# Local attention scores in three column groups of 32, and the edge products as one block-diagonal product

## The diff under test

The local scores of a pair go to three column groups of 32, with two tiles of 126 windows each, and are turned by two transposes. The tanh is taken shift by shift in all chunks. The bands are 126 wide; the columns that reach into the next tile are laid side by side in a tile of their own, one transpose for a batch turns them, and one product of 320 columns with a block diagonal of the rows of x adds the five edges. GpSimd builds this block diagonal from rows that eight new loads bring. In SyncE's order the loads of bvc, wproj, scalec and projb move behind the rows of x, the bias table and the new loads. The order of sums on VectorE and of warming products on TensorE changes.

```diff
+VW = 32
+PAIR = 2 * P
+NX = (NT - 1) * WIN
...
-        v9 = sb("v9", [128, WIN, C])
+        v9 = sb("v9", [128, WIN, VW])
...
-        aw = sb("aw", [P, 2 * NT, GROUPS_T * WIN])
+        aw = sb("aw", [P, 2 * NT, P])
         awT = sb("awT", [P, 2, NT, P])
-        awE = sb("awE", [P, 2, NT - 1, P])
+        awE = sb("awE", [P, 2, P])
+        aw_next = sb("aw_next", [P, 2, NT * WIN])
+        x_next = sb("x_next", [NX, B, C])
+        xE = sb("xE", [P, B, NT, C])
+        own = sb("own", [NX, 2, NT // 2])
...
-            sp.dma_start(bvc[:, :], col(qkv_b[2 * C:3 * C])).then_inc(attw_in, 16)
-            sp.dma_start(wproj[:, :], proj_w).then_inc(attw_in, 16)
-            sp.dma_start(scalec[:, :], bass.AP(scale.tensor, 0, [[0, 128], [1, 1]])).then_inc(foldw_in, 16)
-            sp.dma_start(projb[:, 0, :], bass.AP(proj_b.tensor, 0, [[0, P], [1, C]])).then_inc(foldw_in, 16)
...
             sp.wait_ge(pad_set, 2)
             for b in range(B):
                 j, hf = b // 2, b % 2
...
             sp.dma_start(table_ext.ap()[LEAD + TABLE:EXT], rtable[0:rest]).then_inc(ext_out, 16)
+            for b in range(B):
+                for first, row, n in ((1, 0, 3), (2, 3, 2)):
+                    sp.dma_start(x_next[WIN * row:WIN * (row + n), b, :],
+                                 bass.AP(xrow.tensor, (b * L + first * P) * C, [[PAIR * C, n], [C, WIN], [1, C]])
+                                 ).then_inc(xnext_in, 16)
+            sp.dma_start(bvc[:, :], col(qkv_b[2 * C:3 * C])).then_inc(attw_in, 16)
+            sp.dma_start(wproj[:, :], proj_w).then_inc(attw_in, 16)
+            sp.dma_start(scalec[:, :], bass.AP(scale.tensor, 0, [[0, 128], [1, 1]])).then_inc(foldw_in, 16)
+            sp.dma_start(projb[:, 0, :], bass.AP(proj_b.tensor, 0, [[0, P], [1, C]])).then_inc(foldw_in, 16)
...
+            nc.gpsimd.memset(xE[:, :, :, :], 0.0).then_inc(mask_step, 1)
+            nc.gpsimd.memset(own[:, :, :], 1.0).then_inc(mask_step, 1)
+            pool.wait_ge(mask_step, 5)
+            for odd in range(2):
+                row0 = odd * WIN * (NT // 2)
+                t = own[:, odd, :]
+                nc.gpsimd.affine_select(out=t, in_=t, compare_op=ALU.is_ge, fill=0.0, base=-row0,
+                                        pattern=[[-WIN, NT // 2]], channel_multiplier=1).then_inc(mask_step, 1)
+                pool.wait_ge(mask_step, 6 + 2 * odd)
+                nc.gpsimd.affine_select(out=t, in_=t, compare_op=ALU.is_ge, fill=0.0, base=row0 + WIN - 1,
+                                        pattern=[[WIN, NT // 2]], channel_multiplier=-1).then_inc(mask_step, 1)
+                pool.wait_ge(mask_step, 7 + 2 * odd)
+            pool.wait_ge(xnext_in, 2 * B * 16)
+            for b in range(B):
+                nc.gpsimd.tensor_tensor(xE[0:NX, b, :, :].rearrange("p (m k) c -> p m k c", k=2),
+                                        x_next[:, b, :].unsqueeze(1).unsqueeze(2).to_broadcast([NX, NT // 2, 2, C]),
+                                        own[:, :, :].rearrange("p k m -> p m k").unsqueeze(3)
+                                        .to_broadcast([NX, NT // 2, 2, C]), ALU.mult).then_inc(xE_set, 1)
...
+                e = es[:, j, :, :].rearrange("p (u b) r -> p b u r", b=2)[:, h, :, :]
+                groups = P // WIN
                 nc.vector.tensor_tensor(
                     aw[:, :, :].rearrange("p (u b) (g r) -> p b u g r", b=2, r=WIN)[:, h, :, :, :],
-                    es[:, j, :, :].rearrange("p (u b) r -> p b u r", b=2)[:, h, :, :].unsqueeze(2)
-                    .to_broadcast([P, NT, GROUPS_T, WIN]),
-                    band[:, :, :].unsqueeze(1).to_broadcast([P, NT, GROUPS_T, WIN]), ALU.mult).then_inc(aw_done, 1)
+                    e.unsqueeze(2).to_broadcast([P, NT, groups, WIN]),
+                    band[:, 0:groups, :].unsqueeze(1).to_broadcast([P, NT, groups, WIN]), ALU.mult)
+                nc.vector.tensor_tensor(
+                    aw_next[EDGE:P, h, :].rearrange("p (u r) -> p u r", r=WIN), e[EDGE:P],
+                    band[EDGE:P, groups, :].unsqueeze(1).to_broadcast([NE, NT, WIN]), ALU.mult).then_inc(aw_done, 1)
...
             add_chunk(1)
             add_chunk(2)
             add_chunk(3)
-            add_chunk(4, 0)
             window_softmax(0)
-            add_chunk(4, 1)
             window_weights(0)
             window_sums(0)
             window_weights(1)
             nc.vector.memset(pr[:, :, NW:NP], 0.0).then_inc(edge_set, 1)
-            add_chunk(4, 2)
-            add_chunk(5, 0, 1)
+            add_chunk(4)
             first_rows(0)
             first_moments(0, 1)
-            add_chunk(5, 2)
+            add_chunk(5, 0)
             weights()
             first_normalize()
+            add_chunk(5, 1, 2)
             weights_out()
...
-                for r0, r1 in ((0, RC),) if k < WHOLE else ((r, r + 1) for r in range(lo, hi)):
-                    act.wait_ge(sum_dve, RC * k + r1)
-                    t = ts[:, k % TS, r0:r1, :]
+                for r in range(lo, hi):
+                    act.wait_ge(sum_dve, RC * k + r + 1)
+                    t = ts[:, k % TS, r, :]
                     nc.scalar.activation(t, t, ACT.Tanh).then_inc(tanh_w, 1)
...
-                nc.scalar.activation(frow[:, :], ps[:, 2 * j, 0:HALF], ACT.Copy).then_inc(f_copied, 1)
+                nc.scalar.activation(frow[0:3 * VW, 0:PAIR], ps[0:3 * VW, 2 * j, 0:PAIR], ACT.Copy).then_inc(f_copied, 1)
...
-                nc.scalar.activation(awE[0:TAIL, n, 0:4, EDGE:P], ps[0:TAIL, t, HALF:HALF + 4 * NE]
-                                     .rearrange("p (i n) -> p i n", n=NE), ACT.Copy)
-                nc.scalar.activation(awE[0:TAIL, n, 4, EDGE:P], ps[0:TAIL, t + 1, HALF:HALF + NE],
-                                     ACT.Copy).then_inc(awT_ev, 1)
+                nc.scalar.activation(awE[0:NX, n, EDGE:P], ps[0:NX, t, HALF:HALF + NE], ACT.Copy).then_inc(awT_ev, 1)
...
-            tanhs(3, 0, 2)
+            tanhs(3, 0, 1)
             window_exp(0)
-            tanhs(3, 2, 3)
+            tanhs(3, 1, 3)
...
-                    if r == 0 or k >= WHOLE:
-                        pe.wait_ge(tanh_w, tanhs_until(k, r))
-                    for h in range(2):
-                        c0 = HALF * h + TAIL - res
-                        ins = mm(ps[C * h:C * h + C, 2 * j, 0:HALF], v9[:, res, :], ts[:, k % TS, r, c0:c0 + HALF],
+                    pe.wait_ge(tanh_w, tanhs_until(k, r))
+                    for g in range(3):
+                        c0 = PAIR * g + TAIL - res
+                        ins = mm(ps[VW * g:VW * g + VW, 2 * j, 0:PAIR], v9[:, res, :], ts[:, k % TS, r, c0:c0 + PAIR],
                                  start=res == 0, stop=res == WIN - 1)
...
-                for i in range(NT // 2):
-                    ins = tp(ps[0:P, 4, 128 * i:128 * i + 128], frow[:, P * i:P * i + P], ident[:, :])
+                for i in range(2):
+                    ins = tp(ps[0:P, 4, 3 * VW * i:3 * VW * i + 3 * VW], frow[0:3 * VW, P * i:P * i + P],
+                             ident[0:3 * VW, 0:3 * VW])
...
-                    return 4 * (i % 3) + 2 * (i // 3) + hf
+                    return 2 * (3 * (i % 2) + i // 2) + hf
 
                 for i in range(NT):
                     tp(ps[0:P, t + i // 3, P * (i % 3):P * (i % 3) + P], aw[:, tile(i), 0:P], ident[0:P, 0:P])
 
-                for i in range(NT - 1):
-                    o = ps[0:TAIL, t + i // 4, HALF + NE * (i % 4):HALF + NE * (i % 4) + NE]
-                    ins = tp(o, aw[EDGE:P, tile(i), P:P + TAIL], ident[EDGE:P, EDGE:P])
-                ins.then_inc(awT_mm, 1)
+                tp(ps[0:NX, t, HALF:HALF + NE], aw_next[EDGE:P, hf, 0:NX], ident[EDGE:P, EDGE:P]).then_inc(awT_mm, 1)
...
-                    last = i == NT - 1
-                    ins = mm(ps[0:P, OUT[b], C * i:C * i + C], awT[:, hf, i, :], xr[0:P, j, i, hf, :], start=True,
-                             stop=last)
-                    if not last:
-                        ins = mm(ps[0:P, OUT[b], C * i:C * i + C], awE[:, hf, i, :], xr[0:P, j, i + 1, hf, :],
-                                 start=False, stop=True)
-                ins.then_inc(tok_mm, 1)
+                    mm(ps[0:P, OUT[b], C * i:C * i + C], awT[:, hf, i, :], xr[0:P, j, i, hf, :], start=i == 0,
+                       stop=False)
+                pe.wait_ge(xE_set, b + 1)
+                mm(ps[0:P, OUT[b], 0:(NT - 1) * C], awE[:, hf, :], xE[:, b, 0:NT - 1, :].rearrange("p i c -> p (i c)"),
+                   start=False, stop=True).then_inc(tok_mm, 1)
...
-            stay_warm(1, 4)
+            stay_warm(1, 2)
             window_scores(0)
+            stay_warm(1, 1)
             weights()
             window_scores(1)
+            stay_warm(1, 1)
             window_scores(2)
             window_rows(0)
+            stay_warm(1, 2)
             window_scores(3)
             window_up(0)
             window_up(1)
```

(14 more changed lines are left out.)

## What the kernel has to compute

```python
WIN = 9                                    # n_w = 750 - 9 + 1 = 742
x_win = x[:, idx]                          # [4, 742, 9, 64]
x_ctr = x[:, WIN // 2:WIN // 2 + n_w]
key = jnp.einsum('nwsc,cu->nwsu', x_win, W_key)
qry = jnp.einsum('nwc,cu->nwu', x_ctr, W_qry)
score = jnp.einsum('nwsu,u->nws', jnp.tanh(qry[:, :, None, :] + key + b), v)
weight = jax.nn.softmax(score, axis=2)
out = jnp.einsum('nwsc,nws->nwc', x_win, weight)
...
h = out
h = h + attention(layernorm(h))            # q, k, v, relative bias, softmax, projection, layernorm
h = h + experts(layernorm(h))              # 8 experts, the two best of each row
```

## The kernel as it stood

| What | Value |
| --- | --- |
| time of three runs | 216.8 us median (214.24 to 218.44) |
| time of the profiled execution | 215.77 us |
| its span in the profile | 214.0 us |
| TensorE matmul busy | 194.3 us (91%) |
| VectorE busy | 124.8 us (58%) |
| ScalarE busy | 122.8 us (57%) |
| GpSimd busy | 63.3 us (30%) |
| share of TensorE in the chain that ended last | 76% |
| sums of queries and keys (L346, VectorE) | 18, 946 ns each |
| score products (L1050, TensorE) | 72 records, 12.6 us busy |

### Its profile

The page is one execution under the profiler, slowest core; times in us unless marked ns, Lnnn a source line. Parts: engine busy times, 40 slices in busy tenths (PEclk is TensorE's granted clock), DMA queues, the critical chain, the costliest instruction groups (busy, mean ns, idle before and its releaser), DMA issues.

```text
span 214.0 us, 3483 instructions
## 1 busy us (share of the span) xinstructions
PE 194.3 (91%) x1155; PEld 110.4 (52%) x1155; DVE 124.8 (58%) x385; ACT 122.8 (57%) x240; POOL 63.3 (30%) x84
## 2 busy tenths in 40 slices
PE   6998998799979999999998799997999999999961
PEld 6544494488554647474664365434434543444321
DVE  4597877756765428664739747756932383323440
ACT  0586682535766774757573873856535595464610
POOL 3000003041199003420241143276250323323540
PEclk9999999999999999999999999999669999999995
DMA  4234165000000000000000058076000590195101
GB/s 122 53 71 82 18 178 100 3 0 2 0 3 0 0 3 2 2 0 3 0 0 2 5 124 170 2 171 124 0 0 0 123 210 1 42 198 94 36 0 36
DMA packets 16899, 10.58 MB, mean 49 GB/s; under 512 B 11188, under 2 KB 16500, under 8 KB 16882
## 3 DMA queue, kind: packets, MB, share of 16 engines
q1 hardware_dynamic: 16402, 10.34, 22.6%
q10 hardware_dynamic: 480, 0.03, 0.2%
HBM read 9.51 MB, written 0.86 MB: 48 GB/s over the span
## 4 chain that ended last, share of the span: by engine, by line
PE 76%; DVE 9%; ACT 4%; issue 3%; POOL 2%; DMA 2%; ACTq 1%; POOLq 0%; DVEq 0%
PE ps L1326 14%; PE ps L1334 10%; PE ps L1218 8%; PE ps L1245 7%; PE ps L1230 7%; PE ps L1050 5%; PE ps L1342 3%; PE ps L1102 3%; PE ps L1161 3%; PE ps L1257 2%; PE ps L1282 2%; PE ps L1105 2%; DMA tokb<-in_L_tok_b 2%; PE ps L1006 2%; PE ps L1274 2%
## 5 line engine op out<-in xcount | busy, mean ns | idle before, releaser
L996 ACT ACTIVATE ts<-ps,b1s 128x378 f32<-128x378 f32 x64 | 33.4, 576 | 29.1 <-PE ps L1326 29.0
L1326 PE MATMUL ps<-nS,w1s 64*128 64x378 f32 x128 | 37.0, 535 | 0.0
L676 DVE CUSTOM_DVE_ANT_0 ts<-ps,hankel 126x742 f32<-126x742 f32 x24 | 22.3, 930 | 24.4 <-PE ps L1218 24.4
L940 ACT ACTIVATE xT<-ts,nmax 126x742 f32<-126x742 f32 x24 | 21.8, 910 | 13.6 <-DVE nmax L676 13.5
L1334 PE MATMUL ps<-ts,w2s 128*64 128x378 f32 x128 | 25.6, 517 | 1.5 <-DVE ts L811 1.2
L948 ACT ACTIVATE pT<-ps 126x378 f32<-126x378 f32 x48 | 20.5, 479 | 3.2 <-PE ps L1230 3.0
L1230 PE MATMUL ps<-ident,xT 126*126 126x126 f32 x144 | 20.2, 277 | 2.3 <-ACT pT L948 2.3
L1326 PEld LDWEIGHTS ps<-nS,w1s 64*128 64x128 f32 x128 | 14.5, 191 | 14.4 <-ACT ts L996 5.9
L1218 PE MATMUL ps<-kS,qk 64*126 64x372 f32 x96 | 21.7, 523 | 0.0
L1230 PEld LDWEIGHTS ps<-ident,xT 126*126 126x126 f32 x144 | 15.5, 142 | 11.1 <-issue 6.4
L375 POOL TENSOR_TENSOR ln<-ln,half_neg 126x6 f32<-126x6 f32 (+1 forms) x3 | 5.5, 1845 | 49.2 <-DVE ln L572 49.2
(11 more groups left out here) (170 smaller groups left out, 315.9 us busy)
## 6 DMA issues: line engine op xcount, KB each, us to landing
gb<-gate_rows SPq DMA_DIRECT2D x8, 378.0 KB, 6.1
qk<-gate_rows SPq DMA_DIRECT2D x8, 378.0 KB, 6.9
xT<-in_x_columns SPq DMA_DIRECT2D x2, 375.0 KB, 3.7
hankel<-table_ext SPq DMA_DIRECT2D x1, 675.3 KB
xr<-in_x SPq DMA_DIRECT2D x4, 157.5 KB
out<-h SPq DMA_DIRECT2D x4, 157.5 KB
w1s<-in_L_ffn_W SPq DMA_DIRECT2D x2, 256.0 KB
w2s<-in_L_ffn_W SPq DMA_DIRECT2D x1, 256.0 KB
```

The source lines that it names most:

```text
L676: nc.vector.tensor_tensor_reduce(out=sc[:, i % 2, :].rearrange("p (h m) -> p h m", h=2), in0=s, in1=bias, scale=-1.0, scalar=BIG, op0=ALU. ...
L940: nc.scalar.activation(pr[:, i % 2, 0:NW], sc[:, i % 2, :], ACT.Exp, bias=nmax[:, i % 2:i % 2 + 1], scale=-1.0, accum_out=rsum[:, i:i + 1] ...
L996: nc.scalar.activation(ge[:, k % RG, :], ps[:, k % 4, 0:HALF], ACT.Gelu, bias=b1s[:, k % E:k % E + 1]).then_inc(gelu_done, 1)
L1326: mm(ps[:, k % 4, 0:HALF], w1s[rows, e, :], nS[rows, b, HALF * hf:HALF * hf + HALF], start=True, stop=True).then_inc(up_mm, 1)
```

## Timing with the edit

New time over old: 1.0725, so slower.

The changed kernel took 230.78 us (median of 4 runs, 230.08 to 231.47) against 215.65 us before on the same chip: 1.0725 times the time, 95% interval 1.0624 to 1.0825. It is slower by 15 us, where 6 us were forecast. Runs more than 1.5% above the fastest of the same kernel are left out of this and the later ratios; beside the first four experiments two of seven runs of the kernel before stay, so the intervals there are wide.

The account below looks back on a forecast made before the run. First 52 us: ScalarE tanh feeds TensorE scores, then VectorE softmax, with TensorE the limit in the second half. Late loads 6.5 - 0.7 + 1.7 (sums) - 1.4 (products) = 6 us slower: 222.8 us, between 218.5 and 226.5.

Parts of the forecast that it names:

- The direction and its cause: Whole kernel: slower by over 2% (chance 0.74), mainly because TensorE waits for the later loads of bvc and wproj.
- The step that failed: First scores: bvc and wproj arrive at about 24 us, so the scores end at 27.2 us against 20.7, 6.5 us late.
- The step on the VectorE sums: Local weights and second half's scores: moving two sums behind the weights saves 0.7 us, then costs about 1.7 us.
- The step on cheaper products: Score stage: steps 0.47 us instead of 0.66; one 0.59 us edge product replaces five; 0.7 us a batch, 2.8 in all.
- The 1.4 us that batches 2 and 3 were to give back: Second half of scores: cheaper products of two batches stay hidden, those of the other two give 1.4 us back.
- The rival named in the prediction: Moved loads land before TensorE asks, about 15 us; cheaper products alone give 213.5 us; no chance of its own given.
- its price for the edge products: Each batch: five edge products of 0.22 us become one of about 0.59; with four transposes fewer, 2.8 us in all.

Follow-up runs that it names:

- the first four experiments: Changed kernel with four loads back, 218.26 us; kernel before with new load order alone, 229.07; changed kernel with 15 warming products, 227.96; with all loads early, 218.25.

## Looking back

### Why the prediction was wrong

The direction and its cause were right, the size was not. The main cause of the loss is that the loads of bvc and wproj were put behind nineteen others: TensorE reached the small products at 15.5 us and stood still until 25.74 us for wproj. With those loads (and the two that moved with them, scalec and projb) alone put back the kernel took 218.26 us instead of 230.78; with bvc, wproj and the eight new loads early and scalec and projb left behind it took 218.25 us, so the place of those two is not what cost. With the new order of the loads alone put into the kernel before, the eight new ones ahead and products and sums untouched, it took 229.07 us, 1.062 times the time before (1.044 to 1.081).

The step that failed is the sum of that delay. The prediction had wproj land at 24 us and gave 0.6 us of small products, 2.0 us of tanh and one last step after it, so that the first scores end at 27.2 us, 6.5 us late. They ended at 33.09 us, 12.35 us late. Of the 5.9 us that were missing, three terms explain 5.8:

- 1.7 us are the loads: the eight new ones took 5.79 us of the queue, where 3.5 to 5 us were estimated, and wproj took 2.9 us to land instead of 2.1.
- 1.1 us are work that TensorE does one after the other behind the wait. Two chunks, a warming product and the small products take 4.3 us at full clock; the prediction let the tanh set the pace and counted 3.2. Most of the difference is the warming product of 0.83 us, which the change puts there.
- 3.0 us are the clock, for which there was no term. After 10.3 us of idle TensorE had 0.50 of its clock (1.2 GHz) from 25.7 to 31 us. With 15 warming products through the wait the same work took 4.3 us instead of 7.3, and the kernel 227.96 us instead of 230.78.

On TensorE's idle time the Trainium skill ("TensorE: Matmul & The Clock Gate", What's actually happening) says that the throttled state is the default and that activity releases it; the trace agrees, with granted clocks of 0.50 behind the wait and 1.00 once products had followed each other.

The step on the VectorE sums, two of which move behind the local weights (0.7 us saved and 1.7 us lost), was right in direction and too small. From the end of the first scores to the transposes of batch 2 the delay grew by 4.05 us (from 12.35 to 16.4): 2.4 us are half clock in the last scores (1.09 us instead of 0.63), the row transposes (1.27 instead of 0.66) and the projections (2.89 instead of 1.54), and 1.65 us remain for the order and all else. TensorE had waited 1.49 and 2.41 us for single sums just before. With all loads early this loss stayed: batch 2 began 4.3 us late and the kernel took 218.25 us. With the old order of the sums and two more warming products it began 0.5 us late in a run of 214.74 us (the median of 12 was 216.45 us). The projections were at half clock there too, although no wait of TensorE ahead of them was above 0.9 us; so it is not shown that the two long waits alone bring the half clock, and what the order of the sums costs by itself stays open.

The step on cheaper products was right in price and wrong in what it gives back. The edge product of 320 columns took 0.59 us (forecast 0.59) and a step of the scores 0.49 us (forecast 0.47). The 1.4 us that batches 2 and 3 were to give back did not show: from their first transposes to their last product it is 11.0 us in both kernels. The transposes of the first of them and the first attention scores, now at half clock, took 3.0 us instead of 1.9; the rest, at full clock, took 8.0 us instead of 9.1. So 1.1 us did come back, and the half clock took it.

The four stretches add up: 12.35 + 4.05 + 0 - 1.9 = 14.5 us of span. The last term is the rest of the kernel. In its expert stage the profiled run of the kernel before had half clock for some 7 us (0.50 from 152 to 158 us) and that of the changed kernel had none. Of the eight traces of this case four have such a stretch and four have none, both groups with kernels whose loads are early and kernels whose loads are late; so it is taken for a difference between runs and not for an effect of the change, but that is not shown.

The rival named in the prediction, loads that land by 15 us, would have given 213.5 us by it, 3.3 us less than the 216.8 us from which it counted; it gives no sum for this, and its price for the edge products comes to 2.8 us. With the loads early the kernel took 218.25 us, so this term was wrong too: the cheaper products hardly shorten the score stage. The first scores then end at 20.4 us, where they ended at 20.7 before: the tanhs end only at 19.2 us, and the two warming products that the change puts among these scores, 0.83 us each, hold TensorE beyond that. The last scores wait 1.50 and 2.41 us for sums of VectorE.

### What to carry to other kernels

Before a load is moved back in an issuing queue, ask which engine reaches its wait first and what stands behind it in that engine's order; add up the issue times of all that now goes ahead, small loads too, and the landing on top. Price a long wait of TensorE (here 9 to 10 us) with the work that follows it at half clock, unless something keeps it busy meanwhile. A cheaper product is worth little in a stage where another engine hands over the operands one by one, and a warming product put into such a stage can cost what the cheaper ones save.

### What the runs showed of the hardware

Half clock also came without a long wait. After waits of 1.49 and 2.41 us within 6 us, in which TensorE was busy for 2.09 us, it had 0.52 of its clock over the next 9 us. With all loads early, the old order of the sums and two more warming products it was busy for 2.41 of 4 us (33 to 37 us), with no wait above 0.9 us, and had 0.50 of its clock from 38 to 43 us. In the kernel before it was busy for 7.06 of 9 us (34 to 43 us) and kept the full clock.

A load of 4.5 to 6.8 KB held SyncE's queue for 0.69 us (median), longer than one of 157.5 KB (0.39 to 0.61 us).

VectorE and GpSimd slowed each other. Beside the build of the block diagonal a VectorE product of 126x756 took 1.58 us instead of 0.95 and one of 30x54 took 0.75 us instead of 0.21, and the four products of the build took 6.85 us, against 3.21 us where they ran beside an idle VectorE in the changed kernel. The first product of the build took 2.95 us beside VectorE's sums of queries and keys, which kept their 0.95 us. The Trainium skill ("SBUF — State Buffer", SBUF: two separate sides) says that a VectorE operation with two SBUF inputs and a GpSimd operation that reads SBUF share a pair of ports, which the one that starts first holds for its whole instruction while the other waits; these durations agree with it.
